# Attention values and row sums from one whole-array matmul per key group

## The edit

The value buffer gets 128 columns per key group instead of 64: for the even group 64 of values and then 64 of ones, for the odd group ones first. One matmul over the whole array then gives products and sums of one group, and each group has its own bank of `YS`. In the even group's bank the products are on rows 0 to 63 and the sums on rows 64 to 127, in the odd group's the other way round. The Ln of the sums, the scaling and the copy of the values each become two instructions, one for each group. The ones are written once, at the start.

```diff
-        VR = sb("VR", [128, 6 * 256], BF16, first)
+        VR = sb("VR", [128, 6 * 512], BF16, first)
...
                 for h in range(2):
-                    g = 2 * half + h
-                    e.matmul(YS[h * 64:(h + 1) * 64, 0:512],
-                             VR[:, (j % 6) * 256 + g * 64:(j % 6) * 256 + g * 64 + 64],
-                             E[n % 3][:, h * 512:(h + 1) * 512],
-                             start=(c == 0), stop=(c == len(ch) - 1), tile_position=(0, h * 64))
-                for h in range(2):
-                    ins = e.matmul(YS[h * 64:(h + 1) * 64, 512:1024], ones[:, :],
+                    o = (j % 6) * 512 + (2 * half + h) * 128
+                    ins = e.matmul(YS[:, h * 512:(h + 1) * 512], VR[:, o:o + 128],
                                    E[n % 3][:, h * 512:(h + 1) * 512],
-                                   start=(c == 0), stop=(c == len(ch) - 1), tile_position=(0, h * 64))
+                                   start=(c == 0), stop=(c == len(ch) - 1))
                 ins.then_inc(S["p_av"], 1)
...
-                e.activation(rs[k % 2][:], YS[:, 512:1024], AF.Ln)
+                e.activation(rs[k % 2][0:64, :], YS[64:128, 0:512], AF.Ln)
+                e.activation(rs[k % 2][64:128, :], YS[0:64, 512:1024], AF.Ln)
                 e.drain()
                 e.activation(rs[k % 2][:], rs[k % 2][:], AF.Exp, scale=-1.0).then_inc(S["a_r"], 1)
...
-                o = (j % 6) * 256
-                e.tensor_copy(VR[:, o:o + 256], DK[:, 256:512])
+                slot = VR[:, (j % 6) * 512:(j % 6) * 512 + 512].rearrange("p (u w) -> p u w", u=2)
+                vals = DK[:, 256:512].rearrange("p (u w) -> p u w", u=2)
+                e.tensor_copy(slot[:, :, 0:64], vals[:, :, 0:64])
+                e.tensor_copy(slot[:, :, 192:256], vals[:, :, 64:128])
...
-                e.tensor_tensor(yT[i % 2][:, half * 512:(half + 1) * 512], YS[:, 0:512], rs[k % 2][:],
-                                OP.mult).then_inc(S["v_y"], 1)
+                for h in range(2):
+                    rows = slice(h * 64, (h + 1) * 64)
+                    ins = e.tensor_tensor(yT[i % 2][rows, half * 512:(half + 1) * 512],
+                                          YS[rows, h * 512:(h + 1) * 512], rs[k % 2][rows, :], OP.mult)
+                ins.then_inc(S["v_y"], 1)
...
-            e.memset(ones[:], 1.0)
+            e.memset(VR[:], 1.0)
```

More of the change, by code:

```diff
@@ L148, in build_nc @@
         masks = sb("masks", [128, 256], BF16, first)
-        ones = sb("ones", [128, 64], BF16, first)
         first.close()
```

## The program it belongs to

```python
def attn(x):
    q, k, v = heads(x @ Wq.T, 16), *heads(x @ Wkv.T, 4)
    q, k = rope(q / (norm(q) + EPS)), rope(k / (norm(k) + EPS))
    k, v = repeat(k, 4), repeat(v, 4)
    mask = (cols <= rows) & (cols > rows - 512)
    a = softmax(where(mask, q @ k.T / 8, -inf))
    return (a @ v) @ Wproj.T

x = x + layernorm(attn(layernorm(x)))
x = x + layernorm(relu(layernorm(x) @ w1 + b1) @ w2 + b2)
```

## Where the time went without the edit

| what | value |
|---|---|
| time, median of 3 runs | 1747.45 us (1742.93 to 1749.87) |
| the profiled execution, its own time | 1747.36 us |
| its span, slowest core | 1745.3 us |
| PE busy | 1526.8 us (87%) |
| DVE busy | 751.0 us (43%) |
| ACT busy | 641.3 us (37%) |
| chain that ended last: PE | 69% of the span |
| in that chain: PE YS L395 / PE YS L400 | 4% / 2% |
| L395, product with values, x560 | 115.8 us busy, 409 ns each |
| L400, product with ones, x560 | 110.1 us busy, 387 ns each |
| L437, first feed-forward matmul, x1856 | 440.7 us busy, 380 ns each |

### Its profile

The page is one execution under the profiler, slowest core; times in us unless marked ns, Lnnn a source line. Parts: engine busy times, 40 slices in busy tenths (PEclk is TensorE's granted clock), DMA queues, the critical chain, the costliest instruction groups (busy, mean ns, idle before and its releaser), DMA issues.

```text
span 1745.3 us, 23992 instructions; the slowest of 8 cores (1738.7 to 1745.3 us)
## 1 busy us (share of the span) xinstructions
PE 1526.8 (87%) x7888; PEld 630.5 (36%) x7888; DVE 751.0 (43%) x1362; ACT 641.3 (37%) x1081; POOL 140.1 (8%) x188
## 2 busy tenths in 40 slices
PE   1327779999999988999999999993799999999998
PEld 0112223333333333333333333331344444444443
DVE  1415565555555555545554545421004333333333
ACT  0113545565556544555555655551220000000000
POOL 1001101110111011111101111010000000000000
PEclk9557889999999999999999999997899999999999
DMA  8851112111221131222121211148534445334421
GB/s 146 159 94 52 58 37 91 68 73 62 87 83 73 61 109 61 73 79 92 61 74 68 103 61 73 49 133 152 173 130 147 169 174 184 113 132 169 169 73 61
DMA packets 35638, 175.73 MB, mean 101 GB/s; under 512 B 3984, under 2 KB 4000, under 8 KB 33088
## 3 DMA queue, kind: packets, MB, share of 16 engines
q1 hardware_dynamic: 32400, 117.98, 18.7%
q0 software_dynamic: 3120, 56.22, 13.4%
HBM read 129.61 MB, written 67.11 MB: 113 GB/s over the span
## 4 chain that ended last, share of the span: by engine, by line
PE 69%; issue 12%; DVE 9%; ACTq 4%; ACT 3%; DVEq 2%; POOL 0%; DMA 0%; POOLq 0%
PE FB L437 16%; PE YS L497 13%; PE SS L497 13%; PE DQ L353 6%; PE DK L343 4%; PE YS L395 4%; PE SS L376 3%; PE DQ L414 3%; ACTq L507 3%; PE DQ L437 2%; PE YS L400 2%; DVE sb_qn L639 2%; DVE sb_xr L701 1%; ACT sb_E L532 1%; PE DK L414 1%
## 5 line engine op out<-in xcount | busy, mean ns | idle before, releaser
L437 PE MATMUL FB<-sb_ln3T,sb_w 128*128 128x512 bf16 x1856 | 440.7, 380 | 4.9 <-DVE sb_ln3T L707 1.6
L532 ACT ACTIVATE sb_E<-SS 128x1024 bf16<-128x1024 f32 x280 | 285.3, 1019 | 118.2 <-PE SS L376 117.9
L548 ACT ACTIVATE sb_hst<-FB,sb_b1f 128x512 bf16<-128x512 f32 x232 | 159.3, 687 | 292.9 <-PE FB L437 278.8
L437 PEld LDWEIGHTS FB<-sb_ln3T,sb_w 128*128 128x128 bf16 x1856 | 173.8, 98 | 210.5 <-issue 23.1
L506 ACT ACTIVATE sb_st<-sb_st,sb_epsc 128x1 f32<-128x1 f32 x128 | 36.9, 288 | 441.1 <-DVE sb_st L777 425.7
L395 PE MATMUL YS<-sb_E,sb_VR 128*64 128x512 bf16 x560 | 115.8, 409 | 15.2 <-DVE sb_yT L679 15.0
L353 PE MATMUL DQ<-sb_wq,sb_lnT 128*128 128x512 bf16 x512 | 123.0, 385 | 0.0
L669 DVE TENSOR_TENSOR sb_E<-sb_E,sb_masks 128x1024 bf16<-128x1024 bf16 x112 | 77.0, 687 | 105.7 <-ACT sb_E L532 103.6
L629 DVE TENSOR_REDUCE sb_st<-sb_sq 128x8 f32<-128x512 bf16 (+1 forms) x96 | 57.0, 593 | 145.3 <-ACT sb_sq L519 145.1
L376 PE MATMUL SS<-sb_qT,sb_KT 64*128 64x512 bf16 x560 | 111.7, 395 | 7.6 <-ACT sb_E L532 7.6
L497 PE MATMUL SS<-sb_w,sb_hb 128*128 128x512 bf16 x512 | 111.8, 379 | 0.0
(11 more groups left out here) (78 smaller groups left out, 1552.8 us busy)
## 6 DMA issues: line engine op xcount, KB each, us to landing
hs<-sb_hst SPq DMA_DIRECT2D x64, 512.0 KB, 2.9
sb_xa<-x SPq DMA_DIRECT2D x32, 512.0 KB, 4.8
sb_xr<-x SPq DMA_DIRECT2D x32, 512.0 KB, 5.4
sb_w<-w POOLq DMA_DIRECT2D x8, 2048.0 KB, 32.8
x1s<-sb_xr SPq DMA_DIRECT2D x32, 512.0 KB, 2.6
sb_hb<-hs POOLq DMA_DIRECT2D x4, 4096.0 KB, 16.6
sb_w<-hs POOLq DMA_DIRECT2D x4, 4096.0 KB, 16.5
sb_w<-x1s SPq DMA_DIRECT2D x32, 512.0 KB, 4.5
```

What stands on the lines that cost most here:

```text
L437: ins = e.matmul(f_bank(f)[:, :], w1[:, off:off + 128], ln3T[sup % 2][:, c * 512:(c + 1) * 512], start=(c == 0), stop=(c == 7))
L532: e.activation(E[n % 3][:, :], SS[:, :], AF.Exp, scale=0.125).then_inc(S["a_exp"], 1)
L548: e.activation(hst[b % 2][:, (f % 4) * 512:(f % 4) * 512 + 512], f_bank(f)[:, :], AF.Relu, bias=b1f[:, m:m + 1]).then_inc(S["a_f"], 1)
```

## Expected

TensorE was taken to set the attention stage's pace, except for a wait on ScalarE and VectorE once per query tile. The terms -18 + 17 + 6 = +5 us gave 1752 us, 8 in 10 between 1734 and 1768.

## Measured

Slower: a run takes 1.5% more time than it did.

The changed kernel is slower: 1.0152 times the kernel before (95% interval 1.0116 to 1.0188), some 26 us. Its median over four runs, 1789.97 us (1771.85 to 1881.55), holds two runs in which one die showed a lower clock and which the ratio leaves out; the other two took 1771.85 and 1775.13 us, and a fifth run 1772.89 us. The profiled execution took 1771.85 us, its span on the slowest core 1769.9 us (1745.3 before).

The account below looks back on a forecast made before the run.

Parts of the forecast that it names:

- saving of 18 us on the matmuls: Attention key steps: two whole-array matmuls for four save 0.1 us a step, about 0.7 us a tile, 18 us.
- 17 us for the second scaling in the middle of full tiles: Middle of a query tile: the second scaling is not hidden by VectorE's rope, 0.7 us a tile, about 17 us.
- 6 us for the short tiles: Eight shorter tiles: fewer steps to hide the added Ln and scaling, charged 6 us.
- most of the second Ln hidden: Middle of a query tile: VectorE's rope, which the scaling waits for, hides most of the second Ln of 0.59 us.
- the longer scaling and the added 1.28 us just fit into 2.2 us: Tile's end: scaling plus added Ln (0.59 us) and scaling (0.69 us) fit between the old scaling's start and next product.
- the split work costs by its columns and not by its rows: Each added Ln (0.59 us) and scaling (0.69 us), twice a tile, runs over 512 columns whatever the rows.

## Afterwards

### Why the prediction was wrong

The forecast was 1752 us, between 1734 and 1768, from a saving of 18 us on the matmuls, 17 us for the second scaling in the middle of full tiles and 6 us for the short tiles. (Both 18 and 17 stand for 0.7 us in each of 24 full tiles.) The change measured 1.5% slower, some 26 us, and took 1771.85 us in the profiled execution. The main cause is that the results leave `YS` in twice as many instructions: with the old matmuls kept, the Ln and the scaling cut in two of 64 rows each made the kernel 2.0% slower by themselves (1782.36 us against 1747.4), and with the new matmuls kept and neither cut, it was 1.0% faster (1730.47 us).

- **The saving was right.** The forecast was 0.1 us a step, 0.7 us a full tile, 18 us. The new matmuls without the split gave 17 us; a full tile fell from 35.23 to 34.64 us, 0.59 us. Another 0.23 us a tile went into a longer wait for the scaling in a tile's middle, 0.61 us in place of 0.38.
- **The second scaling showing in a tile's middle was right, mechanism and size.** The forecast was 0.7 us a tile with most of the second Ln hidden. The wait of the middle product was 0.61 us with the new matmuls and no split, 0.74 us with the second Ln added, and 1.43 us with the second scaling as well: 0.13 us for the Ln, of its 0.59 us, and 0.69 us for the scaling.
- **The step that failed: that at a tile's end the longer scaling and the added 1.28 us just fit into 2.2 us.** From a tile's last product to the next tile's first it took 4.43 us before, 4.31 us with the new matmuls alone, and 4.63 us with the change. The split costs 0.32 us there, where the forecast had nothing. The forecast put the longer chain against the pace of the old matmuls, and at that pace it did fit: with the split and the old matmuls the stretch took 4.44 us. With the faster matmuls TensorE is ready before the scaling is done, and the chain of waits there runs through the second Ln, the Exp and both scalings. Leaving out either the second Ln or the second scaling brings the stretch back to 4.31 or 4.32 us. So the split costs a typical full tile some 0.8 us in its middle and 0.3 us at its end; measured over 18 full tiles it is 1.13 us each (644.4 us against 624.1), which makes about 27 us over 24 where 17 us was forecast.
- **The term that was too small: 6 us for the short tiles.** Taking both splits away from the changed kernel shortened the profiled span by 41.1 us (1769.9 to 1728.8). Of it 20.3 us lay in the 18 full tiles, 9.9 us ahead of the first of them, 6.8 us in three stretches at the seam between the two sequences, 1.9 us in the three behind it and 4.7 us in the last two; the end of the kernel took 2.4 us more. An estimate: if the six other full tiles cost 1.13 us each, 6.8 us, then 14 us are left around the short tiles, the seam and the edges. In a short tile each half has fewer steps, both scalings stand in front of work that TensorE waits for, and matmuls behind a long wait could be slower: at the seam a wait of 2.93 us (1.41 before) was followed by eight matmuls in 2.93 us that took 1.89 us before.
- **The two costs do not add up.** With the second scaling taken away the kernel took 1742.55 us, a gain of 30 us; with the second Ln taken away 1755.47 us, a gain of 19 us; with both taken away the gain was 1.0152 - 0.9903, 2.5% or 43.5 us. Either ends the delay at a tile's end by itself, some 0.3 us in each of 24 full tiles, so the two single gains count it twice.

The assumption that the split work costs by its columns and not by its rows held: a scaling of 64 rows by 512 columns took 689 ns, one of 128 rows 691 ns. The Trainium skill, "VectorE: DVE Perf Modes", section "The TRN2 errata", gives for an fp32 tensor_tensor add a formula in the element count along the free dimension alone, 691 ns at 512. The trace agrees with it for this multiplication, 691 ns. The Trainium skill, "TensorEngine Tiling (Array Packing)", section "Performance Considerations", warns that tiling speeds up TensorE but not the way out of PSUM. No run here tests that as it stands; what the runs show is that a way out with twice the instructions cost 35 us with the tiled matmuls and 43.5 us with the whole-array ones.

What stays open is how the cost outside the full tiles divides among single waits and slower stretches of the clock: the rows above show single instructions for the seam alone.

### What to carry to other kernels

When a layout puts results on two sets of partitions or in two banks, count the instructions that read it back before you count the matmuls saved. Here an instruction on half the rows cost as much as on all (689 and 691 ns), and where the next product waited for it, TensorE paid. The layout before, with the products of both groups in one bank on 128 rows, kept that path at one Ln and one scaling. When a change speeds up one engine and lengthens another's chain, check each slack at the new pace, and price short and edge tiles from their own rows: here eight short tiles and the edges made about a third of the cost of the split (14 of 41 us, by the estimate above).

### What the runs showed of the hardware

- Two pairs of matmuls on halves of the array were nearly as fast as two on the whole array: 0.56 us against 0.53 us from the first product to the next scores. Another 0.09 us is saved ahead of the first product, which in the kernel before changed the tiling: eight matmuls of the feed-forward started 1.82 us ahead of it before (801.54 to 803.36 us) and 1.73 us after (780.09 to 781.82 us). Loads into a half came at the start of their matmul, and took 106 to 109 ns for 64 columns (98 ns for 128), while a whole-array load was issued 0.22 us ahead. The Trainium skill, "TensorEngine Tiling (Array Packing)", section "Restrictions and Gotchas", states that column tiling excludes the fast weight load. The longer loads, 106 to 109 ns against 98 ns, agree.
- Writing the ones, 128x3072 bf16, took VectorE 2.6 us at the start and hardly shows: the first output projection began at 129.30 us, against 128.87 before.
